# Edge products on 32-row strips, a second pair of layer-1 banks, and the norm's chain in four parts

**Trace summary.** How to read it: one execution, slowest core, us unless ns; L and a number is a source line. 1 busy time by engine, 2 the same in 40 slices (tenths; PEclk the granted TensorE clock), 3 DMA queues, 4 the chain that set the end, 5 groups by cost and what they waited for, 6 DMA issues and landing times.

```text
span 1536.9 us, 34086 instructions
## 1 busy us (share of the span) xinstructions
PE 1519.5 (99%) x7760; PEld 1292.3 (84%) x7760; DVE 1380.3 (90%) x3583; ACT 1334.9 (87%) x2162; POOL 937.3 (61%) x567
## 2 busy tenths in 40 slices
PE   8999999999999999999999999999999999999996
PEld 8998888888888888888888888888888888888885
DVE  6666899999999999999999999999999999899997
ACT  3337899999999999999999999999999999999997
POOL 5337788778878877887887888788777300000003
PEclk9999999999999999999999999999999999999999
DMA  9964355555555555555555555555545433333332
GB/s 302 334 187 83 57 96 98 93 101 93 99 94 100 93 97 94 102 94 97 94 100 93 100 93 101 93 99 93 101 92 100 88 92 82 90 84 91 83 84 81
DMA packets 339212, 163.16 MB, mean 106 GB/s; under 512 B 273410, under 2 KB 306400, under 8 KB 339180
## 3 DMA queue, kind: packets, MB, share of 16 engines
q1 hardware_dynamic: 172635, 152.02, 37.1%
q0 software_dynamic: 166400, 10.51, 13.5%
q10 hardware_dynamic: 145, 0.26, 0.0%
HBM read 81.66 MB, written 80.19 MB: 105 GB/s over the span
## 4 chain that ended last, share of the span: by engine, by line
PE 98%; DVE 1%; ACT 0%; DMA 0%; issue 0%; SPq 0%; DVEq 0%; ACTq 0%
PE bank L679 12%; PE bank L680 12%; PE bank L681 12%; PE l_both L651 6%; PE l_both L643 6%; PE l_both L652 6%; PE bank L664 6%; PE l_both L644 6%; PE bank L663 6%; PE l_both L645 6%; PE bank L665 6%; PE bank L692 6%; PE bank L592 5%; PE bank L726 3%; PE l_both L568 1%; PE bank L568 1%
## 5 line engine op out<-in xcount | busy, mean ns | idle before, releaser
L523 POOL DMA_INDIRECT node_sums<-sums_out,rows_out x400 | 843.2, 2108 | 218.5 <-issue 212.1
L1094 DVE TENSOR_TENSOR h_lo<-h,h_hi 128x500 fp32r<-128x500 f32 x400 | 270.0, 691 | 54.9 <-ACT h_hi L823 53.5
L680 PE MATMUL bank<-h_lo,w_hi 128*128 128x500 f32 x800 | 311.2, 389 | 0.0
L679 PE MATMUL bank<-h_hi,w_hi 128*128 128x500 f32 x800 | 311.2, 389 | 0.0
L681 PE MATMUL bank<-h_hi,w_lo 128*128 128x500 f32 x800 | 310.6, 388 | 0.0
L818 ACT ACTIVATE h<-bank,b_col 128x500 f32<-128x500 f32 x400 | 269.9, 675 | 39.0 <-PE bank L681 34.2
L1167 DVE TENSOR_TENSOR h_lo<-h,h_hi 128x1000 fp32r<-128x1000 f32 x200 | 240.9, 1205 | 27.3 <-ACT h_hi L864 22.7
L823 ACT ACTIVATE h_hi<-h 128x500 fp32r<-128x500 f32 x400 | 249.3, 623 | 17.9 <-ACT h L818 4.2
L855 ACT ACTIVATE h<-l_both 128x1000 f32<-128x1000 f32 x200 | 201.8, 1009 | 56.0 <-PE l_both L652 48.1
L864 ACT ACTIVATE h_hi<-h 128x1000 fp32r<-128x1000 f32 x200 | 207.2, 1036 | 2.5
L1138 DVE TENSOR_SCALAR out_rows<-y_rows,mean,rstd 125x128 f32<-125x128 f32 x573 | 200.7, 411 | 0.0
(11 more groups left out here) (126 smaller groups left out, 2870.6 us busy)
## 6 DMA issues: line engine op xcount, KB each, us to landing
x_in<-xT SPq DMA_DIRECT2D x200, 250.0 KB, 4.7
out<-out_rows SPq DMA_DIRECT2D x192, 250.0 KB
node_sums<-out_rows SPq DMA_DIRECT2D x30, 625.0 KB, 8.2
agg_in<-node_sums SPq DMA_DIRECT2D x200, 93.8 KB
edges<-edge_rows SPq DMA_DIRECT2D x50, 196.0 KB, 6.2
node_sums<-sums_out,rows_out POOLq DMA_INDIRECT x400, 4.4
out<-y_rows SPq DMA_DIRECT2D x7, 240.0 KB
yT<-target_rows SPq DMA_DIRECT2D x2, 195.3 KB
```

The costliest lines, as they stand in the source:

```text
L523: nc.gpsimd.indirect_dma_start(table, bass.IndirectOffsetOnAxis(ap=rows_out[:, b, u:u + 1], axis=0), sums_out[:, b, u, :], None, bounds_ch ...
L679: nc.tensor.matmul(o, w2_hi[:, t, cols], h1_hi[:, d, t, :], start=(t == 0), stop=False)
L680: nc.tensor.matmul(o, w2_hi[:, t, cols], h1_lo[:, d, t, :], start=False, stop=False)
L1094: nc.vector.tensor_tensor(h2_lo[:, d, m, :], h2[:, m, :], h2_hi[:, d, m, :].bitcast(F32), ALU.subtract).then_inc(h2_lo_ready, 1)
```

**Timings so far.**

- median of 3 runs: 1541.38 us (1541.14 to 1541.69)
- the profiled execution's own time: 1538.73 us
- its span: 1536.9 us
- TensorE busy: 1519.5 us, 99%
- VectorE busy: 1380.3 us, 90%
- ScalarE busy: 1334.9 us, 87%
- GpSimd busy: 937.3 us, 61%
- TensorE's granted clock, mean: 0.998

**Reference program.**

```python
def reference(x, src, dst, edge_attr_48, W1, b1, W2, b2, W3, b3):
    # x 100000 x 128, edge_attr_48 50000 x 48, dst sorted; all float32
    agg_edge = segment_sum(edge_attr_48, dst, num_segments=100000)   # 100000 x 48
    h = silu(concatenate([x, agg_edge], axis=1) @ W1 + b1)           # 256
    h = silu(h @ W2 + b2)                                            # 256
    return layernorm(x + (x + h @ W3 + b3))                          # 128
```

**Modification.**

- The 48 edge rows of a group now take a full 128-row tile: the high part in 64 rows (48 features, and features 32 to 47 once more), the rest and ones for the bias in the other 64. The host lays out the matching weights (`edge_W1`), in which the copied rows carry the weight's low part. One product per half of layer 1 takes all of that.
- What is left of the weight's low part, for features 0 to 31, is four products per pair of groups, each on 32 rows: two read `aggT`, two `agg_rest`, a copy of 32 rows on other partitions, made by two DMAs per pair. They write the four banks of the pair.
- Layer 1 has a second pair of banks; the turned result goes into bank 0 or 2 of these once they have been read, in place of a bank of its own.
- The sums are turned in even steps, for groups s+2 and s+3, in place of odd steps for s+1 and s+2. Each group's sums are loaded by two DMAs, the second for the 16 features that stand twice.
- The norm's chain runs as 4 operations in each of four steps, in place of 9 and 7 in two of four. `LAG`, the distance from a group to its scaling, goes from 9 to 11; the last steps catch up.
- The four products `keep_awake` at the start are left out, and raw weights share memory with other tiles.

```diff
+TILE_ROWS = 32
-LAG = 9
+LAG = 11
+CHAIN = (range(0, 4), range(4, 8), range(8, 12), range(12, 16))
 ...
+    def agg_slot(self, k):
+        return 0 if (self.off + k) % 2 == 0 else 1 + (self.off + k) // 2 % 2
 ...
-        aggT = sb("aggT", [AGG_ROWS, 2, GROUP], F32R)
+        aggT = sb("aggT", [128, 3, GROUP], F32R)
+        agg_rest = sb("agg_rest", [128, GROUP], F32R)
 ...
-        l1_ps, l2_ps = bank[0:2], bank[2:4]
-        l3_ps, yT_ps, aggT_ps = bank[4], bank[5], bank[6]
+        l1_ps, l2_ps = (bank[0:2], bank[2:4]), bank[4:6]
+        l3_ps, aggT_ps = bank[6], bank[7]
+        y_ps = (bank[0], bank[2])
 ...
+            def copy_rest(s):
+                if s.has(2):
+                    sp.wait_ge(agg_hi_ready, s.done(3))
+                    if s.has(0):
+                        sp.wait_ge(rest_done, s.pairs(0))
+                    for d in range(2):
+                        at = edge_rows_of(d)[0]
+                        sp.dma_start(agg_rest[at + TILE_ROWS:at + 2 * TILE_ROWS, :].bitcast(F32),
+                                     aggT[at:at + TILE_ROWS, s.agg_slot(2 + d), :].bitcast(F32)).then_inc(rest_copied, 16)
 ...
+                    sp.dma_start(to[:, :, 0:EDGE_DIM], rows).then_inc(agg_landed[s.slot(4, AGG_RING)], 16)
+                    sp.dma_start(to[:, :, EDGE_DIM:], rows[:, :, TILE_ROWS:]).then_inc(agg_landed[s.slot(4, AGG_RING)], 16)
 ...
-                nc.tensor.matmul(o, w1e_hi[:, cols], aggT[:, d, :], start=False, stop=False)
-                nc.tensor.matmul(o, w1e_lo[:, cols], aggT[:, d, :], start=False, stop=True).then_inc(l1_done, 1)
+                nc.tensor.matmul(l1_ps[d][m][:, 0:GROUP], w1e[:, d, m * 128:(m + 1) * 128], aggT[:, s.agg_slot(0), :],
+                                 start=False, stop=True).then_inc(l1_done, 1)
+
+            def layer_1_rest(s):
+                pe.wait_ge(rest_copied, s.landed(0, 2, per=32))
+                for d in range(2):
+                    for m in range(HALVES):
+                        k = 2 * d + m
+                        rows = slice(k * TILE_ROWS, (k + 1) * TILE_ROWS)
+                        moving = aggT[rows, s.agg_slot(d), :] if m == 0 else agg_rest[rows, :]
+                        last = nc.tensor.matmul(l1_ps[d][m][:, 0:GROUP], w1e_rest[rows, m * 128:(m + 1) * 128], moving,
+                                                start=(d == 1), stop=False)
+                last.then_inc(rest_done, 1)
 ...
             def step(s):
                 if s.has(0):
                     pe.wait_ge(x_lo_ready, s.done(0))
-                    if s.has(-1):
-                        pe.wait_ge(h1_ready, s.done(-1))
+                    if even:
+                        if s.has(-1):
+                            pe.wait_ge(h1_ready, s.done(-1))
+                        if s.has(-5):
+                            pe.wait_ge(y_rows_ready, s.done(-5))
+                        for m in range(HALVES):
+                            layer_1_nodes(s, m)
+                        if s.has(2) and not first:
+                            turn_sums(s)
+                        if s.has(-4):
+                            pe.wait_ge(y_rows_ready, s.done(-4))
+                        layer_1_rest(s)
+                    for m in range(HALVES):
+                        if not even:
+                            layer_1_nodes(s, m)
+                        if m == 0:
+                            pe.wait_ge(aggT_ready, s.done(0))
+                        layer_1_edges(s, m)
 ...
                 layer_3(s)
                 layer_2(s)
                 turn_y(s)
```

More of the change, by code:

```diff
@@ L110, in slot, with landed @@
         return (self.off + k) % ring
-    def landed(self, k, ring=RING):
-        return self.ring_no * (16 * RING // ring) + 16 * ((self.off + k) // ring + 1)
+    def agg_slot(self, k):
+        return 0 if (self.off + k) % 2 == 0 else 1 + (self.off + k) // 2 % 2
+    def landed(self, k, ring=RING, per=16):
+        return self.ring_no * (per * RING // ring) + per * ((self.off + k) // ring + 1)
     def group(self, k):
@@ L205, in build_gnn @@
         x_flat = x_in[:].rearrange("p g n -> p (g n)")
+        out_flat = out_rows[:].rearrange("p g j c -> p (g j c)")
+        raw_at = [zero_cols + zero_cols % 2]
+        for n in (HID, HALVES * HID):
+            raw_at.append(raw_at[-1] + n)
+        w1x_raw = within(out_flat, raw_at[0], 128, (HID,))
+        w2_raw = within(out_flat, raw_at[1], 128, (HALVES, HID))
+        w3_raw = within(out_flat, raw_at[2], 128, (HALVES, NODE_DIM))
+        w1e_raw = within(agg_in[:].rearrange("p a j c -> p (a j c)"), 0, 128, (3, HID))
         reach = within(y_flat, 2 * CHUNK * EDGE_TILE, chunks, (CHUNK, groups))
@@ L286, in build_gnn, with scaled_at @@
         drain = [Step(0, s, groups) for s in range(groups, groups + 3)]
-        held, last = groups - LAG, groups - RING
+        held, last = groups - RING - 1, groups - RING
+        caught_up = {last + 5: (last - 6, last - 5), last + 6: (last - 4, last - 3), last + 7: (last - 2,)}
+        def scaled_at(s):
+            return [Step(0, g + LAG, groups) for g in caught_up.get(s.off, ())] if not s.in_loop and s.off in caught_up else [s]
         FILL_PARTS = 120
-        assert held == last - 1 and last % RING == 0 and NORM_BATCH == RING // 2
+        assert last % RING == 0 and NORM_BATCH == RING // 2 and LAG == RING + 3
         def node_steps(eng, step):
@@ L328, in _ @@
                 load_edges(c, c)
[L329 to L335, removed]
+            for dst, src in ((w1x_raw, W1[0:NODE_DIM, :]),
+                             (w1e_raw, edge_W1),
+                             (w2_raw, W2.rearrange("(t p) n -> p t n", p=128)),
+                             (w3_raw, W3.rearrange("(t p) n -> p t n", p=128)),
                              (b2_col[:], b2), (b3_col[:], b3)):
@@ L357, in _, with store_group @@
                 zero_table(k)
+            def copy_rest(s):
[7 more added lines that the diff above has]
+                                     aggT[at:at + TILE_ROWS, s.agg_slot(2 + d), :].bitcast(F32)).then_inc(rest_copied, 16)
+            def store_group(s):
+                if s.has(-LAG):
+                    sp.wait_ge(norm_done, s.done(-LAG))
+                    sp.wait_ge(act_scaled, s.done(-LAG))
+                    sp.dma_start(out[bass.ds(s.first_node(-LAG), GROUP), :]
+                                 .rearrange("(p j) c -> p (j c)", j=NODES_J),
+                                 out_rows[0:NODES_P, s.slot(-LAG, OUT_RING), :, :].rearrange("p j c -> p (j c)"))\
+                        .then_inc(out_stored[s.slot(-LAG, OUT_RING)], 16)
             def step(s):
@@ L370, in step @@
                         .then_inc(x_landed[s.slot(3)], 16)
+                if not s.in_loop and s.group(0) == -2:
+                    copy_rest(s)
                 if s.has(4):
@@ L379, in step @@
                     at = s.slot(4, 2) * TURN_ROWS
[L380 to L390, removed]
+                    rows = table[bass.ds(s.first_node(4), GROUP), :].rearrange("(p j) c -> p j c", j=NODES_J)
+                    to = agg_in[0:NODES_P, s.slot(4, AGG_RING) // 2, :, at:at + TURN_ROWS]
+                    sp.dma_start(to[:, :, 0:EDGE_DIM], rows).then_inc(agg_landed[s.slot(4, AGG_RING)], 16)
+                    sp.dma_start(to[:, :, EDGE_DIM:], rows[:, :, TILE_ROWS:]).then_inc(agg_landed[s.slot(4, AGG_RING)], 16)
+                for t in scaled_at(s):
+                    store_group(t)
+                if s.off % 2 == 0 and s.has(0):
+                    copy_rest(s)
             node_steps(sp, step)
@@ L575, in spread_next @@
                     spread_half(c + 2, b, n)
[L577 to L581, removed]
             def sum_chunk(c, b):
@@ L632, in _, with turn_sums @@
                     sum_chunk(4 * i + k, k % 2)
+            def turn_sums(s):
+                for k in (2, 3):
+                    pe.wait_ge(agg_landed[s.slot(k, AGG_RING)], s.landed(k, AGG_RING, per=32))
+                if s.has(1):
+                    pe.wait_ge(aggT_ready, s.done(1))
+                for j in range(NODES_J):
+                    last = nc.tensor.transpose(
+                        aggT_ps[0:2 * TURN_ROWS, j * NODES_P:(j + 1) * NODES_P],
+                        agg_in[0:NODES_P, s.slot(2, AGG_RING) // 2, j, :], ident[0:NODES_P, 0:NODES_P])
+                last.then_inc(aggT_done, 1)
+            pe.wait_ge(dve_setup, NEEDS_READY)
+            turn_sums(Step(0, -2, groups))
             sum_chunk(chunks - 2, 0)
             sum_chunk(chunks - 1, 1)
-            pe.wait_ge(dve_setup, NEEDS_READY)
-            pe.wait_ge(weights_split, 10)
+            pe.wait_ge(weights_split, SPLITS)
             def layer_1_nodes(s, m):
@@ L697, in step @@
                 if s.has(0):
-                    first = not s.in_loop and s.group(0) == 0
+                    even, first = s.off % 2 == 0, not s.in_loop and s.group(0) == 0
                     pe.wait_ge(x_lo_ready, s.done(0))
```

(167 more changed lines are left out.)

167 lines of the change are left out of this document (52 added, 115 removed).

**Effect.** Slower: a run takes 4.2% more time than it did.

The changed kernel takes 1607.94 us (median of 4 runs, 1599.82 to 1608.75) against 1541.54 us: 1.042 times as long, 95% interval 1.038 to 1.046.

What follows compares the result with a forecast made beforehand. TensorE was taken to bound the node stage: a step falls from 6.98 to about 6.78 us, 40 us over 200 steps, plus 1 us for fillers; 1541.4 - 41 is about 1500 us, range 1478 to 1532.

Steps and rivals of the forecast that it cites:

- What bounds the kernel: Node stage, 200 steps of one group: TensorE busy 500.00 of 500.00 us sets the time, about 13.96 us per pair.
- The added copies lie off the path and cost nothing: Copies for the small products: DMA at a share of 0.53, over 10 us before their use, no time added.
- Four products on 32 rows at about the price of one: Layer-1 edge products: four small ones side by side, 0.4 to 0.6 us against 0.9, saving 0.3 to 0.5 us per pair.
- VectorE and ScalarE just keep up, at 13.56 us per pair: Node-stage steps: VectorE (6.5 us) and ScalarE (6.4 us) follow with small stalls, at about 6.78 us per step.
- the chain in four parts takes away VectorE's long step: Norm's chain: 17 small operations spread over four steps remove the long VectorE step, 7.6 us against 6.7.
- the second pair of layer-1 banks loosen ScalarE's hand-over: Layer 1: a second pair of banks loosens ScalarE's handover, helping it keep up; no separate size given.
- The start of the stage: Start of the node stage: leaving out four filler products gives 1 us.
- The strongest way to the slow side: Small products run one after another, 0.23 us each, plus layout changes and a copy stall: 1561 us; slower 0.11.

**Why the prediction was wrong.**

It said 1500 us, between 1478 and 1532, against 1541 us for the kernel before; the changed kernel takes 1608 us.

- **What bounds the kernel.** It named TensorE, busy for all of 500 us with 14.0 us per pair of groups: right for the kernel before.
- **The added copies lie off the path and cost nothing: this is the step that failed.** The forecast put the copies at nothing and had no term for the second load of the sums or for the loads' shorter lead. It was argued from the DMA engines' share of 0.53 and from more than 10 us between a copy and its use. Neither is what counted. The load of the sums is issued by the same queue (SyncE's) behind the store and the copies, and the store waits for ScalarE's scaling in the same step; the transposes had moved one step nearer to that load and in front of the small products. So one even step hands to the next through ScalarE, queue, landing and transposes, 15.7 us in the pair where it was read, against 14.0 us of TensorE's work before; the pair became 14.67 us in the mean. **This is the main cause of the slowdown:** TensorE waits 0.66 us per pair before the transposes for the load of the sums, because the queue issues it too late; with the loads alone moved one step earlier the kernel took 1551.7 us, 13 us more than the kernel before in place of 66, with all packets still moved; with the copies alone left out it took 1555.3 us, 17 us more. The kernel before with its load one step later stayed at 1539.0 us, so the lead alone does not do it. What the second load and the transposes' new place cost by themselves, no run shows.
- **Four products on 32 rows at about the price of one.** The forecast let them run side by side for 0.4 to 0.6 us with both changes of layout. The mechanism was right: they start within 10 ns. The size was off. In the kernel with the loads one step earlier the group costs 0.42 us, the four transposes ahead of it 0.53 us until the next start in place of 0.35, the product behind it 0.33 us in place of 0.23, and 0.08 us is saved where transposes no longer stand before a layer-3 product. Sum 0.62 us for slots worth 0.91: 0.29 us saved per pair, just under the 0.3 to 0.5 us of the forecast. The Trainium skill, TensorEngine Tiling (Array Packing), Key Properties, says that changing the tiling mode drains TensorE; the 0.18 and 0.10 us at the two edges agree with that. The Trainium skill, TensorE: Matmul & The Clock Gate, Measured speedup vs the span model, has 3.07 times for four row tiles of 32 rows and 512 columns. Here, with 500 columns, 0.91 to 0.42 us is 2.2 times, and 1.3 times with the two edges, and the measurement decides.
- **VectorE and ScalarE just keep up, at 13.56 us per pair.** Half right. With the loads early the pair takes 13.94 us, not the 13.71 us of TensorE's own work (14.00 less 0.29), as short waits for the rest of h2 (the part that VectorE splits off for layer 3) give 0.23 us back. That the chain in four parts takes away VectorE's long step holds: with the chain in two parts again the kernel took 21 us more. But what stays is not VectorE's load: with a third of VectorE's scaling left out the time was 1548.1 us, and TensorE's weight loads waited for that rest for 33.6 us, as against 34.6 us. The trace points to the order of ScalarE's work in even steps, where layer 1 ends later; no run moved that. The forecast had the second pair of layer-1 banks loosen ScalarE's hand-over. ScalarE waits for layer 1 for 104.4 us in all with the loads early, against 48.1 us in the kernel before; no run changed the banks alone.
- **The start of the stage.** Counted as a gain of 1 us for four filler products left out. It costs 12.5 us over the first 20 groups: TensorE is idle for 7.4 and 3.8 us before transposes of the sums, and the clock falls to its lower level with that. Without the copies only one such wait is left (6.9 us) and the start costs 7.2 us. With the loads one step earlier it costs 15.1 us, more than the 9.8 us by which that kernel's span is longer than before, and the long wait, 11.4 us, is for a copy. From 100 to 150 us the queue waits for GpSimd's scatter of the sums in both kernels (30.3 us in all in the one before, 22.3 us in the changed one), so the scatter alone does not explain the difference. What holds up the rest of the start, no run isolated.
- **The strongest way to the slow side** was that the small products run one after another, 1561 us. It named the wrong mechanism: they run side by side, and the slowdown came from the queue. With the loads early, leaving out the small products and their copies took the time from 1551.7 to 1497.9 us, so together these cost 54 us.

**What to carry to other kernels.**

When a transfer is added to a queue, follow that queue in program order: what it waits for, what stands behind it, and which engine's work of the same period waits for that. If this closes a round, compare the round's length with the period of the engine that bounds the kernel; a low share of busy DMA engines (0.53 before the change here) says nothing about it. Loading one step earlier broke the round here with the buffers that were there. Price a change of tiling by its two edges as well, and when the bounding engine's work gets shorter by a few per cent, check the order of hand-overs on engines that are above 90% busy.

**What the runs showed of the hardware.**

- Two copies of 62.5 KB each between SBUF partitions held the issuing queue for 1.2 to 2.7 us, 1.26 us in the median (changed kernel, 200 to 1500 us); the two loads of a group's sums took 0.90 and 0.82 us in the median, and x, 250 KB, 0.38 us. So the time that an issue holds the queue does not follow the bytes.
- The four transposes went from 0.35 to 0.53 us until the next start when products on 32 rows followed them, and the first full product behind those took 0.33 us in place of 0.23. The kernel before at the same place:

```profile
812.24 0.59 PE L726 MATMUL bank<-ident,agg_in 125*128 125x125 f32 x4
812.59 0.47 PE L663 MATMUL bank<-h_hi,w_hi 128*128 128x500 f32 x1
```

- TensorE was idle from 122.6 to 134.0 us in the kernel with the earlier load. In the window of 10 us in which it took up work again its granted clock was 0.56 in the mean, and its full products started every 0.42 us at first, in place of 0.23:

```profile
130.00:140.00 10.00, 6.00 (x20) 4.46 (x21) 3.88 (x7) 5.05 (x9) 6.34 (x4) 0.56 0.42 63
```
